# Sparse attention on TensorE: gather passes of 128 rows, near values in column quarters, and a turn grouped by array shape

**Profiler page.** One profiled execution on the slowest core, in us unless ns is written; L12 is line 12 of the kernel. 1 busy time (PEld: TensorE's weight loads), 2 busy tenths in 40 slices (PEclk: granted clock), 3 DMA queues, 4 the chain that ended last, 5 costly groups with the idle time before them and its releaser, 6 DMA issues. The chain is left out here.

```text
span 858.8 us, 16021 instructions
## 1 busy us (share of the span) xinstructions
PE 691.6 (81%) x6020; PEld 470.7 (55%) x6069; DVE 484.6 (56%) x1613; ACT 352.1 (41%) x957; POOL 150.0 (17%) x248
## 2 busy tenths in 40 slices
PE   4559997988989989899899844899894895498980
PEld 2337655665656756467566534777684585233350
DVE  1794656564857848577656440444437235426767
ACT  2424424445364553635544410343233324533335
POOL 0320003500017000180000034001147022102003
PEclk9557956879997999879999956999897588699995
DMA  7021020020020200202000063000013000002601
GB/s 275 0 85 66 1 75 2 2 75 2 2 75 2 76 2 2 75 2 71 7 2 2 2 208 115 1 17 22 18 51 92 1 1 0 1 0 61 138 1 49
DMA packets 23443, 35.98 MB, mean 42 GB/s; under 512 B 6724, under 2 KB 15048, under 8 KB 22344
## 3 DMA queue, kind: packets, MB, share of 16 engines
q1 hardware_dynamic: 21832, 32.73, 12.0%
q0 software_dynamic: 1536, 2.23, 0.9%
HBM read 29.54 MB, written 5.28 MB: 41 GB/s over the span
## 5 line engine op out<-in xcount | busy, mean ns | idle before, releaser
L657 ACT ACTIVATE P<-P,mx 128x256 f32<-128x256 f32 (+1 forms) x96 | 49.3, 513 | 108.3 <-DVE mx L849 108.3
L440 PE MATMUL bank<-OH,KG 128*128 128x512 bf16 (+1 forms) x224 | 77.8, 420 | 11.1 <-issue 7.6
L844 DVE CUSTOM_DVE_ANT_0 P<-bank,C 128x256 f32<-128x256 f32 (+1 forms) x96 | 40.9, 426 | 68.6 <-PE bank L463 50.0
L831 DVE TENSOR_TENSOR Gs<-bank,GT 128x512 f32<-128x512 f32 x96 | 66.0, 687 | 21.2 <-PE bank L440 19.0
L646 ACT ACTIVATE PT<-bank 128x256 f32<-128x256 f32 (+1 forms) x128 | 44.9, 351 | 62.9 <-PE bank L491 55.5
L458 PE MATMUL bank<-KL,QT 128*128 128x128 f32 (+1 forms) x256 | 54.1, 298 | 0.0
L509 PEld LDWEIGHTS bank<-CK,PT 128*128 128x128 f32 (+1 forms) x192 | 34.7, 220 | 31.8 <-issue 21.6
L509 PE MATMUL bank<-CK,PT 128*128 128x32 f32 (+1 forms) x192 | 39.8, 292 | 11.1 <-ACT PT L646 10.9
L440 PEld LDWEIGHTS bank<-OH,KG 128*128 128x128 bf16 (+1 forms) x256 | 20.2, 99 | 48.8 <-issue 40.8
L458 PEld LDWEIGHTS bank<-KL,QT 128*128 128x128 f32 x256 | 45.2, 221 | 0.9 <-issue 0.4
L489 PE MATMUL bank<-C,P 128*128 128x128 f32 (+1 forms) x128 | 44.3, 346 | 1.2 <-ACT P L657 1.2
(11 more groups left out here) (340 smaller groups left out, 1629.0 us busy)
## 6 DMA issues: line engine op xcount, KB each, us to landing
BC<-idxd SPq DMA_DIRECT2D x8, 1536.0 KB, 6.2
GB<-gt_d SPq DMA_DIRECT2D x8, 512.0 KB, 13.4
W<-L_ffn_W SPq DMA_DIRECT2D x2, 1024.0 KB, 7.6
ys_d<-Ys SPq DMA_DIRECT2D x23, 64.0 KB, 1.5
xs_d<-zero SPq DMA_DIRECT2D x5, 256.0 KB, 7.2
XT<-x_features SPq DMA_DIRECT2D x4, 256.0 KB, 7.5
result<-X SPq DMA_DIRECT2D x4, 256.0 KB, 2.5
C<-shape_constants SPq DMA_DIRECT2D x1, 800.0 KB, 8.2
```

What stands on the lines that cost most here:

```text
L440: t = pe.matmul(bk[:, :], part, one, start=(n == 0), stop=(n == len(terms) - 1))
L657: act.activation(Pk, Pk if far else bank[RING["score", k]][:, 0:width], ACT.Exp, scale=SCALE, bias=m.mx[:, k % SLOTS["P"], 1:2], accum_out ...
L831: v.tensor_tensor(m.Gs[:, f % SLOTS["Gs"], :].rearrange("p (t k) -> p t k", k=32), bank[RING["gather", k]][:, :].rearrange("p (t k) -> p t ...
L844: v.tensor_tensor_reduce(out=m.P[:, k % SLOTS["P"], 0:width], in0=bk[:, 0:width], in1=c(f"mask{16 * r if future else r % 4}"), scale=1.0, ...
```

**Starting point.**

| | us |
|---|---|
| median of the timed runs | 868.76 |
| lowest, highest of three | 868.1, 877.99 |
| the profiled execution | 860.57 |
| its span, first to last instruction | 858.8 |
| attention loop in it, by the near scores' first and the values' last | 51.8 to 490 |
| mean granted clock of TensorE | 0.841 |

**Task.**

```python
c_kv = x @ W_dkv
I = einsum('bths,h->bts', relu(q_i . k_i), idx_w)          # index scores
I = where(local, inf, I); I = where(causal, -inf, I)        # the last 64 keys are always in
_, idx = top_k(I, 96)                                       # 96 keys for each query
key_c = (c_kv @ W_uk)[b, idx]; value = (c_kv @ W_uv)[b, idx]
key_r = pope((x @ W_kr)[b, idx], angle of the place 0..95 in the list)
scores = (q_c . key_c + q_r . key_r) * scale
out = softmax(scores) @ value;  out @ W_out
```

**Modification.**

1. *Every gather pass has 128 rows.* A new tile `KT` holds all three parts of 32 source positions above each other (96 rows, the last 32 are zero), `KZ` holds part 2 of 64 positions with 64 zero rows. ScalarE copies both from `KG` at the piece `parts` 1, four copies for each pair of batches; GpSimd blanks them at the start. For `r` 4 and 5 (32 positions) one pass with `KT` stands in place of two, for `r` 12 and 13 one with `KT` for two of the second half; the other 64-row passes become 128-row passes with `KZ`. Passes of a batch: 1, 1, 2, 2, then 3 four times, then 4, 4, 5, 5. The one-hot compares with `p % 32` where `KT` is used.
2. *Near and future values in four column quarters*, as the far ones were.
3. *The turn by array shape*: `turn` (32x128, then 128x128), `score` (near and future, 128x128), `gather` (128x128), the new `far_score` (128x32), `value` (128x32), `heads` (128x32). The ring of banks follows: turn, score, gather, heads.
4. VectorE does `gathered(k-1)` ahead of `score(k-3)`; ScalarE's `heads` moves to the next turn (`k-9`). One semaphore `turned` stands in place of `vgm` and `ptm`.

```diff
-    put("iotap", np.stack([p, p % 64, 128 + p % 64], 1))
+    put("iotap", np.stack([p, p % 64, 128 + p % 64, p % 32, 128 + p % 32], 1))
...
-        for what, x, runs in (("heads", k - 8, k % 4 == 3), ("turn", k, k - 3 in FAR or 0 <= k - 5 < NSTEP), ("score", k - 3, True),
-                              ("gather", k - 1, k - 1 in FAR)):
+        for what, x, runs in (("turn", k, k - 3 in FAR or 0 <= k - 5 < NSTEP), ("score", k - 3, True), ("gather", k - 1, k - 1 in FAR),
+                              ("heads", k - 8, k % 4 == 3)):
...
-        terms = [(m.KG[:, q, 2 * o, n, :], hot) for n in range(3)]
-        if t0 < 128:
-            terms = [(m.KS[:, q, 2 * o, :], hot), (m.KG[0:64, q, 2 * o, 2, :], hot[0:64])]
-        if t0 >= 192:
-            terms += [(m.KS[:, q, 2 * o + 1, :], hot2), (m.KG[0:64, q, 2 * o + 1, 2, :], hot2[0:64])]
+
+        if t0 < 96:
+            terms = [(m.KT[:, q, 2 * o, :], hot)]
+        elif t0 < 128:
+            terms = [(m.KS[:, q, 2 * o, :], hot), (m.KZ[:, q, 2 * o, :], hot)]
+        else:
+            terms = [(m.KG[:, q, 2 * o, n, :], hot) for n in range(3)]
+        if 192 <= t0 < 224:
+            terms += [(m.KT[:, q, 2 * o + 1, :], hot2)]
+        elif t0 >= 224:
+            terms += [(m.KS[:, q, 2 * o + 1, :], hot2), (m.KZ[:, q, 2 * o + 1, :], hot2)]
         if r == 4 and o == 0:
-            pe.wait_ge(s["prep_dve"], DVE_AT[b // 2, ("parts", 1), 0])
+            pe.wait_ge(s["prep_act"], ACT_AT[b // 2, ("parts", 1), 0])
...
+    def far_score(k):
+        if k not in FAR:
+            return
+        b, r = STEPS[k]
+        q, tq = (b // 2) % 2, 256 * (b % 2) + 16 * r
+        f, bk = FAR[k], bank[RING["score", k]]
+        pe.wait_ge(s["gs"], f + 1)
+        for j in range(4):
+            t = pe.matmul(bk[32 * j:32 * j + 32, 128:256], m.QT[:, q, 8 * tq + 32 * j:8 * tq + 32 * j + 32],
+                          m.Gs[:, f % SLOTS["Gs"], 128 * j:128 * j + 128], start=True, stop=True)
         t.then_inc(s["score"], 1)
...
-        t = pe.matmul(bk[:, c0:c0 + 32], PTk[0:near, 0:128], v, start=True, stop=not far)
         if far:
             f = FAR[k]
             pe.wait_ge(s["vg"], f + 1)
+
+        for j in range(4):
+            t = pe.matmul(bk[32 * j:32 * j + 32, c0:c0 + 32], PTk[0:near, 32 * j:32 * j + 32], v, start=True, stop=not far)
+        if far:
...
     for k in range(TURNS):
-        if 0 <= k - 8 < NSTEP:
-            heads(k - 8)
-        if 0 <= k - 6 < NSTEP:
-            value(k - 6)
         turn(k)
         if 0 <= k - 3 < NSTEP:
             score(k - 3)
         if 0 <= k - 1 < NSTEP:
             gather(k - 1)
+        if 0 <= k - 3 < NSTEP:
+            far_score(k - 3)
+        if 0 <= k - 6 < NSTEP:
+            value(k - 6)
+        if 0 <= k - 8 < NSTEP:
+            heads(k - 8)
...
+        elif what == "parts" and x[1]:
+
+            act.wait_ge(s["prep_dve"], DVE_AT[p, x, 0])
+            if p == 0:
+                act.wait_ge(s["blank"], 1)
+            for n in range(3):
+                act.activation(m.KT[32 * n:32 * n + 32, q, :, :], m.KG[0:32, q, :, n, :], ACT.Copy)
+            act.activation(m.KZ[0:64, q, :, :], m.KG[0:64, q, :, 2, :], ACT.Copy).then_inc(s["prep_act"], 1)
...
+        if 0 <= k - 1 < NSTEP:
+            gathered(k - 1)
         if 0 <= k - 3 < NSTEP:
             score(k - 3)
-        if 0 <= k - 1 < NSTEP:
-            gathered(k - 1)
```

More of the change, by code:

```diff
@@ L181 @@
                           "xt": 1, "out": 1}.get(x[0], 0), 2)
-ACT_AT = raised(lambda x: {"ki": 1, "qi": 1, "mm": 2, "kv": 2, "q": 1, "abs": 1, "exp": 1, "soft": 1, "kl": 2, "turn": 1}.get(x[0], 0), 0)
+ACT_AT = raised(lambda x: {"ki": 1, "qi": 1, "mm": 2, "kv": 2, "q": 1, "abs": 1, "exp": 1, "soft": 1, "kl": 2, "turn": 1,
+                           "parts": x[-1]}.get(x[0], 0), 0)
 DVE_AT = raised(lambda x: {"qi": 1, "sum": x[-1], "top": int(x[-1] == 3), "cq": 1, "q": 1, "soft": 1, "parts": x[-1], "rotv": x[-1],
@@ L203 @@
 RING = ring_banks()
+TURNED = {k: sum(1 for what, x in RING if what == "turn" and x <= k) for k in range(TURNS)}
 def spans(r):
@@ L458, in score @@
         t = pe.matmul(bk[:, 0:near], rows, m.KL[:, q, s0:s0 + near], start=True, stop=True)
-        if far:
-            f = FAR[k]
-            pe.wait_ge(s["gs"], f + 1)
-            for j in range(4):
-                t = pe.matmul(bk[32 * j:32 * j + 32, 128:256], m.QT[:, q, 8 * tq + 32 * j:8 * tq + 32 * j + 32],
-                              m.Gs[:, f % SLOTS["Gs"], 128 * j:128 * j + 128], start=True, stop=True)
-            if future:
-                t = pe.matmul(bk[:, 256:288], rows, m.KF[:, q, o, :], start=True, stop=True)
+        if future:
+            pe.matmul(bk[:, 256:288], rows, m.KF[:, q, o, :], start=True, stop=True)
+        if not far:
+            t.then_inc(s["score"], 1)
+        freed[at] = (s["mx"] if far else s["exp"]), k + 1
+    def far_score(k):
[8 more added lines that the diff above has]
+                          m.Gs[:, f % SLOTS["Gs"], 128 * j:128 * j + 128], start=True, stop=True)
         t.then_inc(s["score"], 1)
-        freed[at] = (s["mx"] if far else s["exp"]), k + 1
     def turn(k):
@@ L516, in value @@
         if future:
-            t = pe.matmul(bk[:, c0:c0 + 32], PTk[0:32, 256:384], m.CM[0:32, q, o, :], start=False, stop=True)
+            for j in range(4):
+                t = pe.matmul(bk[32 * j:32 * j + 32, c0:c0 + 32], PTk[0:32, 256 + 32 * j:288 + 32 * j], m.CM[0:32, q, o, :],
+                              start=False, stop=True)
         t.then_inc(s["val"], 1)
@@ L641, in turn @@
             rows, cols = (128, 256) if far else (near, 128)
-            act.wait_ge(s["ptm"], y + 1)
+            act.wait_ge(s["turned"], TURNED[k])
             if future:
@@ L669, in act_attention @@
     for k in range(TURNS):
-        if 0 <= k - 8 < NSTEP:
-            heads(k - 8)
+        if 0 <= k - 9 < NSTEP:
+            heads(k - 9)
         turn(k)
@@ L815, in one_hot @@
         at = m.BC[:, b % 2, (t0 - 64) * 32:(t0 - 64) * 32 + 512]
-        few = c("iotap")[:, 1:2] if t0 < 128 else c("iotap")[:, 0:1]
+        few = 3 if t0 < 96 else 1 if t0 < 128 else 0
         if r == 4:
@@ L820, in one_hot @@
             v.wait_ge(s["gath"], f - SLOTS["OH"] + 1)
-        t = v.tensor_scalar(m.OH[:, slot, :], at, few, None, ALU.is_equal)
+        t = v.tensor_scalar(m.OH[:, slot, :], at, c("iotap")[:, few:few + 1], None, ALU.is_equal)
         if t0 >= 192:
-            t = v.tensor_scalar(m.OH2[:, slot, :], at, c("iotap")[:, 2:3], None, ALU.is_equal)
+            few = 4 if t0 < 224 else 2
+            t = v.tensor_scalar(m.OH2[:, slot, :], at, c("iotap")[:, few:few + 1], None, ALU.is_equal)
         t.then_inc(s["oh"], 1)
@@ L969, in pool_attention @@
     g.memset(m.Kf[:, :, :], 0.0).then_inc(gp.up(), 1)
+    g.memset(m.KT[:, :, :, :], 0.0)
+    g.memset(m.KZ[:, :, :, :], 0.0).then_inc(s["blank"], 1)
     g.wait_ge(gp.sem, gp.n)
@@ L2083 @@
 g_ld0 g_ld1 g_ld2 g_ld3 g_ld4 g_st0 g_st1 g_st2 g_st3 g_g0 g_g1 g_g2 g_g3 g_nw g_m g_mg g_mb0 g_mb1 g_mb2 g_mb3 g_out""".split()
-PE_SEMS = """prep_pe gath score vgm ptm val hd po xtm e_rank e_xm e_hm e_htm e_ym w_mm
+PE_SEMS = """prep_pe gath score turned val hd po xtm e_rank e_xm e_hm e_htm e_ym w_mm
 n_wgm n_xpm n_gm n_um n_sm n_ym m_enm m_scm m_r1m m_r2m m_ltm m_hem m_exm m_csm m_dem m_gtm""".split()
```

8 lines of the change are left out of this document (4 added, 4 removed).

**After the run.** Run time went down by 4.0%.

The changed kernel takes **836.0 us** (median; 833.2 to 843.5, four runs), the kernel before, on the same chip, 870.8 (868.1 to 878.0, four runs): ratio 0.960, 95% interval [0.952, 0.969]. Ratios here are taken over the undisturbed executions, so a ratio need not be the quotient of two medians. That there is a gain is clear, since none of those 53 runs lies under 849.0 and no run of the change above 843.5; its size is known to a per cent or two. The profiled execution went from 858.8 to 833.8 us of span, 25.0 less, against 29.4 in the prediction's sum.

The account below looks back on a forecast made before the run. The prediction took TensorE alone to pace loop turns without side work. Collected savings of 12.6, 13.8 and 3.0 us sum to 29.4; taken off the 868.8 us median they give 839 us, range 813 to 861 for 8 in 10.

Parts of the forecast that it names:

- (a): Attention-loop gather turn: new order and column quarters cut 2.40 to 2.13 us; 3.2 us a batch, 1.0 for other turns.
- (b): Gather: no 64-row passes; eight a batch, each costing 0.30 us extra, save 2.4 us a batch.
- (c): Gather: four fewer passes a batch at 0.22 us each save 0.9 us a batch.
- (d): Gather's wait for VectorE to free its bank: 0.1 us a gather turn, bounds 0 and 0.3; 1.2 a batch.
- The rival of 0.3 a turn: Gather waits 0.3 us instead of 0.1 in 96 turns, losing another 19 us, total 859; chance 0.20.
- (e): ScalarE's four KT and KZ copies per batch pair: 2.4 us together, half charged, 1.2 a pair; its wait costs nothing.
- The collection: Where the loop's saving arrives: batches 0-1 3.0 us, batches 2-5 13.8, batches 6-7 12.6.
- I leave the mix of levels as it is: Loop's mix of low and high TensorE clock taken as unchanged; a low-clock microsecond does 0.58 of the work.
- the cap: Loop stretches with VectorE loaded: filled to 92%, two seven-turn stretches shrink only 1.8 and 1.2 us.
- The clock: TensorE's granted clock falls over 181 to 490 us as it waits; at 0.74 the total is 897; chance 0.06.
- Everything is collected: Each of eight loop batches saves 6.3 to 7.5 us, 50 to 60 in all, some 814; chance 0.13.
- The quarters are not cheap: Value in the loop: eight near passes take 0.72 us, not 0.07, costing 42 us, total 881; chance 0.03.

Follow-up runs that it names:

- score_first: The changed kernel with VectorE's score work back ahead of the gather's eviction: 826.0 us, ratio 0.961.
- three_filled: Changed kernel with ScalarE's heads earlier, KT/KZ copies later, VectorE's score first, and six added TensorE passes a turn in three stretches: 812.7 us, ratio 0.950.
- quarters_only: The kernel before with near and future values in four column quarters, nothing else: 845.1 us, ratio 0.987.

**Why the prediction was right in the sum and wrong in its places.**

**(a) Order and quarters: right.** 2.08 us for the rebuilt turn against 2.13; near and far value 0.24 against 0.27. Eight near passes take 0.06 to 0.08. The Trainium skill, "TensorE: Matmul & The Clock Gate", section "Wait — 56ns, not 53.3ns?", which wants about 25 ns between starts however narrow the matmul, does not hold here for passes in different column quarters: 0.06 / 8 is 8 ns each. Alone the quarters are worth more than the change of order, which the prediction did not separate: 1.9 against 1.1 in seven turns.

**(b) and (c) Passes: right.** 0.31 for a 64-row pass against 0.30; a turn with five passes before and four now, one of 64 rows gone, saves 0.51 (3.13 to 2.62) against 0.30 + 0.22.

**(d) The gather waits for `mx`: right in size, not in place.** 0.13 for each gather turn of batch 7 against 0.1, by `score_first`; but 1.4 of those 1.6 us stand in two turns, whose bank ScalarE's exponential frees, and the sum of two chains from which the 0.1 came had no ScalarE in it. The rival of 0.3 a turn falls. But the step stopped at its price and did not ask whether the order of VectorE could have been left: it could, and that is worth 10 us by the medians.

**(e) The copies: duration right, effect wrong.** 2.5 us for four against 2.4. "The wait costs nothing" failed here: ScalarE's idle 4.70 us had nothing of TensorE's behind it, but now `pcT` and `Vg` are queued behind the copies, and TensorE waits 4.08 us. The prediction named the exponential there and missed the eviction of heads that had moved one turn later. Charged 1.2 a pair; taking the wait away gave 8.5 and 4.3 us in its two stretches and some 3 in all.

**The collection: wrong in every stretch, and one step goes furthest to explain it.** Three of the prediction's own signs failed: batches 6 and 7 were to be 11 to 14 us shorter (8.0), the stretch of softplus and parts hardly shorter (12 us longer at steps 48 to 53), the granted clock from there to the loop's end near 0.93 (0.87). And what it named as a sign of being wrong came true in batches 2 to 5: the saving stands in the turns but not in the stretches. "I leave the mix of levels as it is" failed. From the granted clock, time at the low level is twice (1 - clock) x length: the earlier trace rows gives 67 us, 44 and 0, the rows of after 48, 71 and 6. By the prediction's own 0.42 the differences are worth 8 us gained, 11 lost and 2.6 lost. That is an estimate: 0.42 was read from a turn that TensorE paces, and step 23 above shows low time that costs nothing.

| batches | predicted | clock | with the clock | measured |
|---|---|---|---|---|
| 0 and 1 | 3.0 | +8.2 | 11.2 | 15.6 |
| 2 to 5 | 13.8 | -11.2 | 2.6 | -0.1 |
| 6 and 7 | 12.6 | -2.6 | 10.0 | 8.0 |
| sum | 29.4 | -5.6 | 23.8 | 23.5 |

The rest, 2 to 4.4 us a row, stays unassigned.

In the windows where VectorE is loaded the cap was too cautious: the seven turns of the earlier trace rows that took 23.6 now take 18.9,

```profile
196.60:215.50 18.90, 17.30 (x290) 11.76 (x294) 17.66 (x79) 7.75 (x30) 0.00 (x0) 1.00 0.01 2
```

with VectorE busy 17.7 of 18.9. The step had taken VectorE's 20.0 us as fixed, but TensorE got ahead: VectorE runs 79 instructions in these turns where it ran 87, none of them shorter (the eviction 0.69 in both), and the rest falls into the next stretch, which has 53 in place of 33. So 4.7 were gained where 1.8 was allowed, and a part of it was paid back behind.

**The rivals.** "The clock" happened in part: batches 2 to 5 fell from 0.90 to 0.84, and with the last two the loop from 181 us on to 0.87, half way from 0.93 to the 0.82 at which all would be lost. "Everything is collected" (814) fell; `three_filled` (812.7) reaches that time, but with edits that the change doesn't have. "The quarters are not cheap" is refuted by 0.06. That the time came out 3 us from the forecast owes something to chance, twice over: the gain by clock in batches 0 and 1 covered more than half of the loss by clock behind them; and the saving was taken off a median 8 us above the profile, where after's median (836.0) equals its profile (835.6). In the profile the sum gave 831, 4.6 too little.

What stays open is what first brings the clock down at 219.1: ahead of it stand idle times of 0.52 and 0.94 us, where before had 1.67 us for `OSUM` at the same place and stayed at the high level, and `quarters_only` had 2.04 and fell. That added work keeps the level up is shown, and that the low level by itself makes a stretch long (`quarters_only`); that the change's tighter turns let it fall, because TensorE has less to do there while VectorE and ScalarE have the same, is argued and not shown.

**What to carry to other kernels.**

Read the price of a change from a turn at the high clock, where edits nearly add up; what arrives is decided in the stretches where other engines are late and where the clock falls: the two stretches here took back some 12 us each, and the ten turns behind each were 5 to 6 us shorter. Look at the granted clock of each stretch before forecasting, ask which stretches will wait more, and keep the slower engine's old order where the new one only lengthens a chain. Compare whole batches and not a stretch alone, since a wait can move from one stretch to the next. Where a piece waits on an in-order engine, list what is queued behind it: the wait's own length says nothing of its cost.
